# A graph layer, attention and routed experts in one Trainium2 kernel: ScalarE's list reordered, the second norm taken from the vertex rows

## The chip, the cores and the metric

One core of one Trainium2 chip. The metric is the device time of one launch in microseconds (us), the median of several runs. All five engines run lists written out by hand, with semaphores between them; the profile is that of one execution.

## What is computed

For 128 graphs of 128 vertices with 128 features each, in float32, the reference does two residual steps, cut here to what matters:

```python
x = x + gnn(layernorm(x), adj)     # silu(rmsnorm(adj @ ln @ W1 + b1)) @ W2 + b2
x = x + ffn(layernorm(x))          # ffn adds its own input, which is the layer norm
def ffn(x):                        # x is already the layer norm
    h = rmsnorm(x); q, k, v = rope(h @ wq), rope(h @ wk), h @ wv
    x = x + softmax(mask(q @ k / sqrt(32))) @ v @ wo
    flat = rmsnorm(x); two experts of eight for each token
    return x + sum(gate * w2(silu(w1(flat)) * w3(flat)))
```

The second layer norm of a row appears twice: inside `h`, where an RMS norm follows it, and as the residual to which the attention's output is added.

## The kernel before, in words

**Two stages.** The first handles the graphs in 32 groups of four and leaves each token as a row in lists sorted by expert, written by indirect DMAs; the second loads tiles of 128 sorted rows and runs the experts. The change touches only the first stage.

**A pipeline of turns.** `pipelined` gives each engine one list of steps per turn. In turn i a step of stage Z works on group i+1, A on i, B on i-1, C on i-2, D on i-3. Turns -1 to 3 and 31 to 34 are written out, with steps left out where their group does not exist; turns 4 to 30 are a hardware loop. Z is the first layer norm, A the graph network, B the queries, keys, values and scores, C the softmax and the attention's output, D routing and the scatter.

**TensorE's turn** (lines 1024 to 1189): `aggregate` (1032), turns of the probabilities for heads 0 to 2 (1136), `gram_aggregate` (1048), the turn for head 3, `hn_turn` (1100), `attend` (1155), `rsum_turn` (1165), `mean_square` (1053), `keys` (1105), `queries_values` (1110, 1117), `project` (1042), `spread` (1063), `hidden_1` (1074, two products, of which the second waits for `logits_done`), `scores` (1123, 1128), `ranks` (1184), `hidden_2` (1079), `gnn_out` (1084, 1089), which waits for the fourth silu.

**VectorE's turn:** the probabilities' copies out of PSUM for heads 0 and 1 (820), `norm_2` (777), which makes `hn`, the reciprocal of the sums (829), the copy for head 2 (820), `gram_product` (710), `stats_1` (698, 704), `slots` (897, a cast to integers), `ms_out` (716), `yT_out` (836), `ropes_k` (785, 791: the second makes `kT` in two halves, each the sum of two SBUF operands), `gates` (863 to 873), `ropes_q` (798), `x2_out` (764 to 769, which ends with `logits_done`), scaling of hidden chunks 0 and 1 (725), `choose` (844 to 856), maxima of two heads (807), scaling of chunks 2 and 3, the other maxima, `ranked`, `x1_out` (739 to 756).

**ScalarE's turn:** exponentials of heads 0 to 2 (545), `agg_out`, exponentials of head 3, the copy of head 3's probabilities (560), `rsum_widen`, `hnT_out`, `numerators` (599), `flat_out` (593), `rsumT_out` (579), `v_out` (537), `rrms_out` (520), `norm_1` (513), `x2_squares` (586), `ln2_out` (573), four silus (525) over the chunks. Exponentials and silus need different activation tables; each turn has two table loads, at 525 and at 545.

**GpSimd's turn:** `tokens_step` (411), `sums_out` (386, 128x512), `rrms_1` (402), `rstd_1` (391 to 397), `ratio_2` (423 to 428), `add_epsilon` (381, 128x512), `ln_logits_out` (435), eight indirect DMAs of `scatter` (462), `rstd_2` (417), `rrms_2` (442 to 451). SyncE loads the next group when `add_epsilon` has released the adjacency buffer, and stores the sums.

Before the change `ln2`, the residual, is made by ScalarE out of `hn` with a ratio of the two norms' factors, in the same turn as `hn`; `x2_out` uses it a turn later.

Of the kernel before, what the change touches and what calls it, by code (L numbers as in the profile page):

```python
# [8 lines left out]
ALU = mybir.AluOpType  # L9
# [54 lines left out]
def gnn_attention_moe(nc, t):  # L64
    ctx = ExitStack()
    with ctx:
# [78 lines left out]
        ratio_parts = sb("ratio_parts", [128, 2, PER_GROUP])  # L145
        ratio2 = sb("ratio2", [128, PER_GROUP])
        ln2 = sb("ln2", [128, PER_GROUP, DIM])
# [213 lines left out]
        def _(pool):  # L361
# [57 lines left out]
            def ratio_2(b):  # L419

                pool.wait_ge(S("ln_var2_done"), b + 1)
                pool.wait_ge(S("rstd2_done"), b + 1)
                pool.tensor_tensor(ratio_parts[:, 1, :], var2[:, 1, :], rstd2[:], ALU.mult)
                pool.tensor_tensor(ratio_parts[:, 0, :], var2[:, 0, :], minus_half[:], ALU.pow
                                   ).then_inc(S("ratio_parts_done"), 1)
                pool.wait_ge(S("ratio_parts_done"), b + 1)
                pool.wait_ge(S("ln2_done"), b)
                pool.tensor_tensor(ratio2[:], ratio_parts[:, 0, :], ratio_parts[:, 1, :], ALU.mult
                                   ).then_inc(S("ratio2_done"), 1)
# [25 lines left out]
            def scatter(d):  # L455
# [4 lines left out]
                for k in range(CHOICES):  # L460
                    for n in range(PER_GROUP):
# [4 lines left out]
            pipelined(pool, [("D", tokens_step), ("D", sums_out), ("A", rrms_1), ("Z", rstd_1),  # L466
                             ("B", ratio_2), ("Z", add_epsilon), ("B", ln_logits_out), ("D", scatter), ("A", rstd_2),
# [24 lines left out]
        def _(act):  # L492
# [29 lines left out]
            def silus(a):  # L522
                for c in range(GNN_CHUNKS):
                    act.wait_ge(S("scaled_done"), 4 * a + c + 1)
                    act.activation(hid[:, c, :], hid[:, c, :], ACT.Silu, scale=rmsw[:, c:c + 1]  # L525
                                   ).then_inc(S("silu_done"), 1)

# [28 lines left out]
            def probsT_out(c):  # L556

                act.wait_ge(S("pT_psum"), 4 * c + 4)
                act.wait_ge(S("y_psum"), c)
                act.copy(probsT[:, HEADS - 1, :], pb[HEADS][:]).then_inc(S("pT_last_done"), 1)  # L560
# [7 lines left out]
            def ln2_out(b):  # L568
                act.wait_ge(S("ratio2_done"), b + 1)
                act.wait_ge(S("hn_done"), b + 1)  # L570
                act.wait_ge(S("x2_done"), b)
                for n in range(PER_GROUP):
                    last = act.activation(ln2[:, n, :], hn[:, n, :], ACT.Copy, scale=ratio2[:, n:n + 1])
                last.then_inc(S("ln2_done"), 1)
# [21 lines left out]
            def numerators(d):  # L596
# [5 lines left out]
                            ("D", numerators), ("D", flat_out), ("C", rsumT_out), ("B", v_out), ("A", rrms_out), ("Z", norm_1), ("C", x2_squares), ("B", ln2_out),  # L602
                            ("A", silus)], once={1: other_weights})
# [37 lines left out]
        def _(dve):  # L641
# [92 lines left out]
            def x1_out(a):  # L734

                for half in range(2):
                    x1 = x1_of(a, half * COLS // 2, (half + 1) * COLS // 2)
                    dve.wait_ge(S("gnn_psum"), 2 * a + half + 1)
                    dve.tensor_tensor(x1, pa[half][:, 0:COLS // 2], x1, ALU.add).then_inc(S("x1_done"), 1)
                    dve.wait_ge(S("x1_done"), 2 * a + half + 1)  # L740

                    dve.sem_inc(S("x1_seen"), 1)
                    for n in range(2 * half, 2 * half + 2):
                        last = dve.bn_stats(stats2[:, n, :], x1_of(a, n * DIM, (n + 1) * DIM))
                last.then_inc(S("stats2_done"), 1)
                dve.wait_ge(S("stats2_done"), a + 1)
                dve.sem_inc(S("stats2_seen"), 1)
                for n in range(PER_GROUP):
                    last = dve.bn_aggr(mv2[:, n, :], stats2[:, n, :])
                last.then_inc(S("mv2_done"), 1)  # L750

                dve.wait_ge(S("mv2_done"), a + 1)
                dve.wait_ge(S("ratio_parts_done"), a)
                dve.tensor_scalar(var2[:, 1, :], mv2[:, :, 1], 1.0 + RMS_EPS, RMS_EPS * LN_EPS, ALU.mult, ALU.add  # L754
                                  ).then_inc(S("var2_done"), 1)
                dve.tensor_scalar(var2[:, 0, :], mv2[:, :, 1], LN_EPS, None, ALU.add).then_inc(S("ln_var2_done"), 1)
# [15 lines left out]
            def norm_2(b):  # L772
                dve.wait_ge(S("rstd2_done"), b + 1)
                dve.wait_ge(S("hnT_psum"), b)
                dve.wait_ge(S("ln2_done"), b)
# [49 lines left out]
            def probsT_out_2(c):  # L825
# [4 lines left out]
                probsT_out(c, range(2, HEADS - 1))  # L830
# [62 lines left out]
            def slots(d):  # L893
# [5 lines left out]
            pipelined(dve, [("C", probsT_out_1), ("B", norm_2), ("C", probsT_out_2), ("A", gram_product),  # L899
                            ("Z", stats_1), ("D", slots), ("A", ms_out), ("C", yT_out), ("B", ropes_k), ("D", gates),  # L900
# [98 lines left out]
        def _(pe):  # L999
# [94 lines left out]
            def hn_turn(b, c):  # L1094
                pe.wait_ge(S("hn_done"), b + 1)
                if c is not None:

                    pe.wait_ge(S("pT_done"), 3 * c + 1)
# [46 lines left out]
            def attend(c, a):  # L1145
                pe.wait_ge(S("pT_done"), 3 * c + 3)
                pe.wait_ge(S("pT_last_done"), c + 1)
# [205 lines left out]
```

## Time and profile before

| | before |
|---|---|
| median of 3 runs | 1489.41 us (1488.57 to 1491.38) |
| the profiled execution's own time | 1486.98 us |
| its span | 1485.2 us |
| TensorE busy (matmul) | 1356.8 us, 91% |
| VectorE, ScalarE, GpSimd busy | 931.7, 1074.3, 994.4 us |
| the chain that ended last, by engine | TensorE 67%, VectorE 14%, "issue" 10% |

Times inside the span are counted from its start. The median lies 2.4 us above the profiled execution's time. In a timeline a line is a start, a duration, the engine, the source line and the operation; "x4" merges neighbours of one kind; brackets hold the idle time of the engine just ahead and what ended it. Matmuls are pipelined and their ends are modelled, so two of them can overlap in the listing.

### The profile page before, as it was taken

The page shows a single profiled execution, that of the slowest core. Times are in us where ns is not written, and L with a number is a line of the kernel's source. Part 1 is how long each engine was busy: PE and PEld are TensorE (multiplying, and loading weights), DVE is VectorE, ACT ScalarE, POOL GpSimd, SP SyncE. Part 2 cuts the span into 40 slices and gives each one's busy share as a digit, 9 for nine tenths or more (in the row PEclk, how much of TensorE's full clock was granted, in tenths as well). Part 3 has the DMA queues.
Part 4 walks back from the last instruction along what each step waited for, and adds up shares of the span by engine and source line. Part 5 has one row for each costly group of instructions (what it writes and reads, how often), then busy time and mean ns, then how long its engine had stood idle before and what let it go on. Part 6 is the DMA issues. An engine that isn't in the chain of part 4 may idle for free.

```text
span 1485.2 us, 45871 instructions
## 1 busy us (share of the span) xinstructions
PE 1356.8 (91%) x12330; PEld 1119.8 (75%) x12363; DVE 931.7 (63%) x3184; ACT 1074.3 (72%) x2929; POOL 994.4 (67%) x1084
## 2 busy tenths in 40 slices
PE   6999899989989998998999739999999999999997
PEld 4666666666666666666666529999999999999996
DVE  4778787887878788787878734444444444444443
ACT  2687878788787878878787727777777677777774
POOL 2357666676766667676666556777777677776776
PEclk9999999999999999999999959999999999999998
DMA  2711111111111111111110124444444544444443
GB/s 97 242 39 60 47 43 64 43 59 43 60 46 44 63 43 61 43 59 45 45 62 29 36 72 61 64 61 61 64 61 61 74 63 61 63 63 61 62 64 38
DMA packets 124755, 90.13 MB, mean 61 GB/s; under 512 B 17328, under 2 KB 111664, under 8 KB 124464
## 3 DMA queue, kind: packets, MB, share of 16 engines
q0 software_dynamic: 47360, 35.16, 17.2%
q1 hardware_dynamic: 76496, 53.36, 12.3%
q10 hardware_dynamic: 864, 1.19, 0.2%
q8 instruction: 15, 0.25, 0.1%
q14 instruction: 20, 0.16, 0.0%
HBM read 41.88 MB, written 47.78 MB: 60 GB/s over the span
## 4 chain that ended last, share of the span: by engine, by line
PE 67%; DVE 14%; issue 10%; POOL 3%; ACT 3%; DVEq 1%; DMA 1%; SPq 1%; POOLq 0%; ACTq 0%
PE pb L1214 12%; PE pb L1219 11%; PE pa L1089 8%; PE pb L1227 6%; PE pa L1227 6%; PE pb L1128 4%; PE pa L1079 4%; PE pa L1074 2%; PE pb L1155 2%; PE pb L1105 2%; PE pa L1236 2%; PE pa L1053 2%; PE pb L1123 2%; ACT hid L525 2%; DVE hid L725 2%
## 5 line engine op out<-in xcount | busy, mean ns | idle before, releaser
L480 POOL DMA_INDIRECT out<-rope_q,token x272 | 423.5, 1557 | 169.4 <-issue 129.2
L618 ACT ACTIVATE hid<-w13e,attention_pack 128x768 f32 x272 | 254.5, 936 | 143.5 <-issue 134.4
L966 DVE TENSOR_TENSOR probsT<-pb,probsT 128x384 f32<-128x384 f32 x272 | 151.7, 558 | 284.5 <-ACT probsT L633 274.4
L462 POOL DMA_INDIRECT sorted<-rows,slot x256 | 249.4, 974 | 92.6 <-issue 88.0
L1214 PE MATMUL pb<-tokT,hid 128*128 128x128 f32 x1632 | 230.7, 278 | 1.4 <-ACT tokT L625 1.1
L1219 PE MATMUL pb<-tokT,hid 128*128 128x128 f32 x1632 | 227.3, 276 | 0.0
L1214 PEld LDWEIGHTS pb<-tokT,hid 128*128 128x128 f32 x1632 | 204.5, 192 | 6.8 <-issue 4.1
L1219 PEld LDWEIGHTS pb<-tokT,hid 128*128 128x128 f32 x1632 | 204.7, 193 | 0.0
L545 ACT ACTIVATE probs<-pb,neg_max 128x128 f32<-128x128 f32 x512 | 182.7, 407 | 0.7 <-DVE neg_max L807 0.3
L1089 PE MATMUL pa<-gnn_pack,hid 128*128 128x128 f32 x1024 | 122.8, 278 | 15.4 <-ACT hid L525 15.4
L1089 PEld LDWEIGHTS pa<-gnn_pack,hid 128*128 128x128 f32 x1024 | 116.7, 192 | 21.5 <-ACT hid L525 21.5
L633 ACT ACTIVATE probsT<-pb 128x384 f32<-128x384 f32 x272 | 128.3, 472 | 2.0 <-PE pb L1214 2.0
L545 ACT ACTIVATION_READ_ACCUMULATOR probs<-pb,neg_max 128x1 f32 x512 | 125.8, 246 | 0.0
L1227 PE MATMUL pb<-w2e,probsT 128*128 x816 | 113.4, 275 | 0.6 <-issue 0.6
L1227 PE MATMUL pa<-w2e,probsT 128*128 x816 | 113.4, 275 | 0.1
L725 DVE SCALAR_TENSOR_TENSOR hid<-pa,early_pack,rrms_cols 128x512 f32<-128x512 f32 x128 | 95.6, 748 | 26.4 <-PE pa L1074 20.7
L417 POOL TENSOR_TENSOR rstd<-var,minus_half 128x4 f32<-128x4 f32 x32 | 33.3, 1039 | 115.9 <-DVE var L754 115.9
L1227 PEld LDWEIGHTS pb<-w2e,probsT 128*128 128x128 f32 x816 | 101.8, 192 | 0.8 <-issue 0.8
L1227 PEld LDWEIGHTS pa<-w2e,probsT 128*128 128x128 f32 x816 | 101.8, 192 | 0.3 <-issue 0.3
L807 DVE TENSOR_REDUCE neg_max<-pb 128x4 f32<-128x512 f32 x128 | 82.0, 683 | 30.1 <-PE pb L1128 30.1
L537 ACT COPY v<-pb 128x288 f32<-128x288 f32 x32 | 12.8, 399 | 118.0 <-PE pb L1117 118.0
L1136 PEld LDWEIGHTS pb<-early_pack,probs 128*128 128x128 f32 x512 | 56.7, 143 | 45.3 <-ACT probs L545 45.3
(197 smaller groups left out, 2773.3 us busy)
## 6 DMA issues: line engine op xcount, KB each, us to landing
probs<-sorted SPq DMA_DIRECT2D x272, 66.0 KB, 2.0
xs<-in_x SPq DMA_DIRECT2D x32, 256.0 KB
adj_in<-in_adj SPq DMA_DIRECT2D x32, 256.0 KB
out<-xs SPq DMA_DIRECT2D x32, 256.0 KB
out<-rope_q,token POOLq DMA_INDIRECT x272, 3.3
sorted<-rows,slot POOLq DMA_INDIRECT x256, 2.3
w13e<-in_w13e SPq DMA_DIRECT2D x1, 3072.0 KB, 12.4
out<-zero_rows SPq DMA_DIRECT2D x1, 2048.0 KB
```

Of the source, the lines that this page charges most:

```text
L462: pool.indirect_dma_start(t["sorted"][:], bass.IndirectOffsetOnAxis(ap=slot[:, n, k:k + 1], axis=0), rows[:, n, :], None).then_inc(scatter ...
L480: pool.indirect_dma_start(t["out"][:], bass.IndirectOffsetOnAxis(ap=token[:, u:u + 1], axis=0), expert_out[:, u, :], None, compute_op=ALU. ...
L545: last = act.activation(probs[:, h, n * 128:(n + 1) * 128], pb[1 + h][:, n * 128:(n + 1) * 128], ACT.Exp, bias=neg_max[:, h, n:n + 1], acc ...
L618: act.activation(w13[:, u % 2, :], w13e[:, bass.ds(expert, 1), :].rearrange("p e n -> p (e n)"), ACT.Copy, scale=norm2[:, 0:1]).then_inc(S ...
L633: act.activation(act_g[:, u % 2, :], pb[u % 2][:, 0:HID_WIDE], ACT.Silu).then_inc(S("g_done"), 1)
L725: dve.scalar_tensor_tensor(hid[:, c, :], pa[c % 2][:], b1g[:, c:c + 1], rrms_cols[:], ALU.add, ALU.mult).then_inc(S("scaled_done"), 1)
L807: dve.tensor_reduce(neg_max[:, h, :], pb[1 + h][:].rearrange("p (b s) -> p b s", b=4), X_AXIS, ALU.max, negate=True).then_inc(S("max_done" ...
L966: dve.tensor_tensor(hhT[:, u % 2, :], pb[2 + u % 2][:, 0:HID_WIDE], act_g[:, u % 2, :], ALU.mult).then_inc(S("hh_done"), 1)
L1089: last = pe.matmul(pa[n // 2][:, cols(n % 2)], hid[:, c, cols(n)], w2g[:, c, :], start=False, stop=(n % 2 == 1 and c == GNN_CHUNKS - 1))
L1214: last = pe.matmul(pb[u % 2][:, cols(c)], w13[:, u % 2, cols(c)], tokT[:, u % 2, :], start=True, stop=True)
L1219: last = pe.matmul(pb[2 + u % 2][:, cols(c)], w13[:, u % 2, cols(HID_CHUNKS + c)], tokT[:, u % 2, :], start=True, stop=True)
L1227: last = pe.matmul((pb[4], pa[2])[u % 2][:, 0:DIM], hhT[:, u % 2, cols(c)], w2e[:, bass.ds(e, 1), c, :].rearrange("p e n -> p (e n)"), sta ...
```

## The change

ScalarE makes `ln2` a turn later (stage C), straight out of the vertex rows with a scale and a shift for each row, and does so ahead of `norm_1`; `norm_1` now stands ahead of `v_out` and `rrms_out`; the squares stand between two pairs of silus. It also copies head 2's probabilities, which VectorE did. VectorE's `gates` move from behind `ropes_k` to behind `slots`; `norm_2` no longer waits for `ln2`. GpSimd makes the scale and shift (five small operations where there were three), takes `rstd_1` ahead of `rrms_1`, and `add_epsilon` ahead of `ratio_2`. TensorE's order stays; two of its waits count differently.

```diff
@@ -142,8 +142,11 @@
         mv2 = sb("mv2", [128, PER_GROUP, 2])
         var2 = sb("var2", [128, 2, PER_GROUP])
         rstd2 = sb("rstd2", [128, PER_GROUP])
-        ratio_parts = sb("ratio_parts", [128, 2, PER_GROUP])
+        var_rstd2 = sb("var_rstd2", [128, PER_GROUP])
         ratio2 = sb("ratio2", [128, PER_GROUP])
+        ln_rstd2 = sb("ln_rstd2", [128, PER_GROUP])
+        minus_mean2 = sb("minus_mean2", [128, PER_GROUP])
+        ln_shift2 = sb("ln_shift2", [128, PER_GROUP])
         ln2 = sb("ln2", [128, PER_GROUP, DIM])
         hn = sb("hn", [128, PER_GROUP, DIM])
         hnT = sb("hnT", [128, COLS])
@@ -420,13 +423,13 @@
 
                 pool.wait_ge(S("ln_var2_done"), b + 1)
                 pool.wait_ge(S("rstd2_done"), b + 1)
-                pool.tensor_tensor(ratio_parts[:, 1, :], var2[:, 1, :], rstd2[:], ALU.mult)
-                pool.tensor_tensor(ratio_parts[:, 0, :], var2[:, 0, :], minus_half[:], ALU.pow
-                                   ).then_inc(S("ratio_parts_done"), 1)
-                pool.wait_ge(S("ratio_parts_done"), b + 1)
                 pool.wait_ge(S("ln2_done"), b)
-                pool.tensor_tensor(ratio2[:], ratio_parts[:, 0, :], ratio_parts[:, 1, :], ALU.mult
-                                   ).then_inc(S("ratio2_done"), 1)
+                pool.tensor_tensor(var_rstd2[:], var2[:, 1, :], rstd2[:], ALU.mult)
+                pool.tensor_tensor(minus_mean2[:], zeros[:], mv2[:, :, 0], ALU.subtract)
+                pool.tensor_tensor(ln_rstd2[:], var2[:, 0, :], minus_half[:], ALU.pow).then_inc(S("ln_rstd2_done"), 1)
+                pool.wait_ge(S("ln_rstd2_done"), b + 1)
+                pool.tensor_tensor(ln_shift2[:], minus_mean2[:], ln_rstd2[:], ALU.mult)
+                pool.tensor_tensor(ratio2[:], ln_rstd2[:], var_rstd2[:], ALU.mult).then_inc(S("ratio2_done"), 1)
 
             def ln_logits_out(b):
                 pool.wait_ge(S("v_done"), b + 1)
@@ -463,8 +466,8 @@
                                                 bass.IndirectOffsetOnAxis(ap=slot[:, n, k:k + 1], axis=0),
                                                 rows[:, n, :], None).then_inc(scattered[n][k], 16)
 
-            pipelined(pool, [("D", tokens_step), ("D", sums_out), ("A", rrms_1), ("Z", rstd_1),
-                             ("B", ratio_2), ("Z", add_epsilon), ("B", ln_logits_out), ("D", scatter), ("A", rstd_2),
+            pipelined(pool, [("D", tokens_step), ("D", sums_out), ("Z", rstd_1), ("A", rrms_1),
+                             ("Z", add_epsilon), ("B", ratio_2), ("B", ln_logits_out), ("D", scatter), ("A", rstd_2),
                              ("C", rrms_2)],
 
                       [("D", tokens_step), ("D", sums_out), ("B", ratio_2), ("B", ln_logits_out), ("D", scatter), ("C", rrms_2)],
@@ -519,11 +522,17 @@
                 act.wait_ge(S("scaled_done"), 4 * a)
                 act.copy(rrms_cols[:], pb[0][:]).then_inc(S("rrms_cols_done"), 1)
 
-            def silus(a):
-                for c in range(GNN_CHUNKS):
+            def silus(a, chunks):
+                for c in chunks:
                     act.wait_ge(S("scaled_done"), 4 * a + c + 1)
                     act.activation(hid[:, c, :], hid[:, c, :], ACT.Silu, scale=rmsw[:, c:c + 1]
                                    ).then_inc(S("silu_done"), 1)
+
+            def silus_1(a):
+                silus(a, range(2))
+
+            def silus_2(a):
+                silus(a, range(2, GNN_CHUNKS))
 
             def hnT_out(b):
                 act.wait_ge(S("hnT_psum"), b + 1)
@@ -555,9 +564,10 @@
 
             def probsT_out(c):
 
-                act.wait_ge(S("pT_psum"), 4 * c + 4)
                 act.wait_ge(S("y_psum"), c)
-                act.copy(probsT[:, HEADS - 1, :], pb[HEADS][:]).then_inc(S("pT_last_done"), 1)
+                for h in range(2, HEADS):
+                    act.wait_ge(S("pT_psum"), 4 * c + h + 1)
+                    act.copy(probsT[:, h, :], pb[1 + h][:]).then_inc(S("pT_last_done"), 1)
 
             def rsum_widen(c):
                 act.wait_ge(S("rsum_done"), c + 1)
@@ -565,12 +575,12 @@
                 act.copy(rsum_wide[:], rsum[:].unsqueeze(3).to_broadcast([128, PER_GROUP, HEADS, HEAD_DIM])
                          ).then_inc(S("rsum_wide_done"), 1)
 
-            def ln2_out(b):
-                act.wait_ge(S("ratio2_done"), b + 1)
-                act.wait_ge(S("hn_done"), b + 1)
-                act.wait_ge(S("x2_done"), b)
-                for n in range(PER_GROUP):
-                    last = act.activation(ln2[:, n, :], hn[:, n, :], ACT.Copy, scale=ratio2[:, n:n + 1])
+            def ln2_out(c):
+                act.wait_ge(S("ratio2_done"), c + 1)
+                act.wait_ge(S("x2_done"), c)
+                for n in range(PER_GROUP):
+                    last = act.activation(ln2[:, n, :], x1_of(c, n * DIM, (n + 1) * DIM), ACT.Identity,
+                                          scale=ln_rstd2[:, n:n + 1], bias=ln_shift2[:, n:n + 1])
                 last.then_inc(S("ln2_done"), 1)
 
             def rsumT_out(c):
@@ -599,8 +609,8 @@
                 act.activation(numer8[:], exponents[:], ACT.Exp).then_inc(S("numer_done"), 1)
 
             pipelined(act, [("C", exps_1), ("A", agg_out), ("C", exps_2), ("C", probsT_out), ("C", rsum_widen), ("B", hnT_out),
-                            ("D", numerators), ("D", flat_out), ("C", rsumT_out), ("B", v_out), ("A", rrms_out), ("Z", norm_1), ("C", x2_squares), ("B", ln2_out),
-                            ("A", silus)], once={1: other_weights})
+                            ("D", numerators), ("D", flat_out), ("C", rsumT_out), ("C", ln2_out), ("Z", norm_1), ("B", v_out), ("A", rrms_out),
+                            ("A", silus_1), ("C", x2_squares), ("A", silus_2)], once={1: other_weights})
 
 
             act.wait_ge(S("ends_done"), 1)
@@ -744,13 +754,13 @@
                         last = dve.bn_stats(stats2[:, n, :], x1_of(a, n * DIM, (n + 1) * DIM))
                 last.then_inc(S("stats2_done"), 1)
                 dve.wait_ge(S("stats2_done"), a + 1)
+                dve.wait_ge(S("ratio2_done"), a)
                 dve.sem_inc(S("stats2_seen"), 1)
                 for n in range(PER_GROUP):
                     last = dve.bn_aggr(mv2[:, n, :], stats2[:, n, :])
                 last.then_inc(S("mv2_done"), 1)
 
                 dve.wait_ge(S("mv2_done"), a + 1)
-                dve.wait_ge(S("ratio_parts_done"), a)
                 dve.tensor_scalar(var2[:, 1, :], mv2[:, :, 1], 1.0 + RMS_EPS, RMS_EPS * LN_EPS, ALU.mult, ALU.add
                                   ).then_inc(S("var2_done"), 1)
                 dve.tensor_scalar(var2[:, 0, :], mv2[:, :, 1], LN_EPS, None, ALU.add).then_inc(S("ln_var2_done"), 1)
@@ -772,7 +782,6 @@
             def norm_2(b):
                 dve.wait_ge(S("rstd2_done"), b + 1)
                 dve.wait_ge(S("hnT_psum"), b)
-                dve.wait_ge(S("ln2_done"), b)
                 for n in range(PER_GROUP):
                     last = dve.tensor_scalar(hn[:, n, :], x1_of(b, n * DIM, (n + 1) * DIM), mv2[:, n, 0:1],
                                              rstd2[:, n:n + 1], ALU.subtract, ALU.mult)
@@ -822,12 +831,11 @@
             def probsT_out_1(c):
                 probsT_out(c, range(2))
 
-            def probsT_out_2(c):
+            def sums_inverse(c):
 
                 dve.wait_ge(S("probs_done"), 4 * c + 4)
                 dve.wait_ge(S("rsum_wide_done"), c)
                 dve.reciprocal(rsum[:], prob_sums[:]).then_inc(S("rsum_done"), 1)
-                probsT_out(c, range(2, HEADS - 1))
 
             def yT_out(c):
                 dve.wait_ge(S("y_psum"), c + 1)
@@ -896,8 +904,8 @@
                 dve.wait_ge(S("rows_free"), d)
                 dve.tensor_copy(slot[:], slot_f[:]).then_inc(S("slot_done"), 1)
 
-            pipelined(dve, [("C", probsT_out_1), ("B", norm_2), ("C", probsT_out_2), ("A", gram_product),
-                            ("Z", stats_1), ("D", slots), ("A", ms_out), ("C", yT_out), ("B", ropes_k), ("D", gates),
+            pipelined(dve, [("C", probsT_out_1), ("B", norm_2), ("C", sums_inverse), ("A", gram_product),
+                            ("Z", stats_1), ("D", slots), ("D", gates), ("A", ms_out), ("C", yT_out), ("B", ropes_k),
                             ("B", ropes_q), ("C", x2_out), ("A", scale_hid_1), ("C", choose),
                             ("B", maxes_1), ("A", scale_hid_2), ("B", maxes_2), ("C", ranked), ("A", x1_out)],
                       once={0: gram_weights, 1: routing_tables})
@@ -1095,7 +1103,7 @@
                 pe.wait_ge(S("hn_done"), b + 1)
                 if c is not None:
 
-                    pe.wait_ge(S("pT_done"), 3 * c + 1)
+                    pe.wait_ge(S("pT_done"), 2 * c + 1)
                 for n in range(PER_GROUP):
                     last = pe.transpose(pb[1][:, cols(n)], hn[:, n, :], ident[:])
                 last.then_inc(S("hnT_psum"), 1)
@@ -1143,8 +1151,8 @@
                 probs_turn(c, range(3, HEADS))
 
             def attend(c, a):
-                pe.wait_ge(S("pT_done"), 3 * c + 3)
-                pe.wait_ge(S("pT_last_done"), c + 1)
+                pe.wait_ge(S("pT_done"), 2 * c + 2)
+                pe.wait_ge(S("pT_last_done"), 2 * c + 2)
                 pe.wait_ge(S("v_done"), c + 1)
                 pe.wait_ge(S("ranked_done"), c)
                 if a is not None:
```

## Rows read from the trace of the kernel before

**Rows 1.** Source line 386 of GpSimd: register work of the loop's turns, first and last start.

```profile
L386 POOLq FUSED_REGOPS  x27: 52/57/57, 108.6 to 783.9; - x27
```

**Rows 2.** Timeline of TensorE, 540 to 560 us: one turn of the loop.

```profile
540.91 3.84 PE L1089 MATMUL pa<-gnn_pack,hid 128*128 128x128 f32 x32 [0.47 <-ACT hid L525]
...
549.54 0.65 PE L1100 MATMUL pb<-early_pack,hn 128*128 128x128 f32 x4 [0.48 <-DVE hn L777]
550.46 1.08 PE L1155 MATMUL pb<-probsT,v 128*32 128x128 f32 x32 [0.27 <-issue]
...
552.78 1.10 PE L1105 MATMUL pb<-hnT,wk 128*128 128x512 f32 x2
...
554.58 1.02 PE L1110 MATMUL pb<-hnT,wq_rot 128*128 128x512 f32 x2
...
557.26 0.60 PE L1063 MATMUL pb<-early_pack,rrms 128*128 128x128 f32 x4
557.69 1.02 PE L1074 MATMUL pa<-agg,gnn_pack 128*128 128x512 f32 x2
559.04 1.13 PE L1074 MATMUL pa<-agg,gnn_pack 128*128 128x512 f32 x2 [0.32 <-DVE logits L769]
```

**Rows 3.** Timeline of ScalarE in the same turn and the end of the one before.

```profile
533.96 0.30 ACT L586 ACTIVATE x_sq<-x 128x128 f32<-128x128 f32 x1
...
535.55 1.26 ACT L573 ACTIVATE ln<-hn,ratio 128x128 f32<-128x128 f32 x4
536.84 1.28 ACT L525 ACT_TABLE_LOAD   x1
538.13 2.72 ACT L525 ACTIVATE hid<-hid,gnn_pack 128x512 f32<-128x512 f32 x4
...
549.10 0.59 ACT L560 COPY probsT<-pb 128x512 f32<-128x512 f32 x1 [0.75 <-PE pb L1136]
...
556.48 0.40 ACT L537 COPY v<-pb 128x288 f32<-128x288 f32 x1 [3.73 <-PE pb L1117]
```

**Rows 4.** Timeline of VectorE in the same turn.

```profile
549.49 0.62 DVE L820 COPY probsT<-pb 128x512 f32<-128x512 f32 x1
...
552.03 0.14 DVE L897 CAST slot<-slot_f 128x8 int32<-128x8 f32 x1
552.96 0.28 DVE L716 TENSOR_SCALAR ms<-pa,ms_least,ms_base 128x4 f32<-128x4 f32 x1 [0.79 <-PE pa L1053]
...
553.92 0.69 DVE L785 TENSOR_TENSOR rope_k<-pb,attention_pack 128x512 f32<-128x512 f32 x1
554.64 1.39 DVE L791 TENSOR_TENSOR kT<-rope_k 64x512 f32<-64x512 f32 x2
...
556.87 1.29 DVE L798 TENSOR_TENSOR rope_q<-pb,attention_pack 128x512 f32<-128x512 f32 x2
558.07 0.55 DVE L764 TENSOR_TENSOR x<-pa,ln 128x384 f32<-128x384 f32 x1
```

**Rows 5.** Timeline of GpSimd in the same turn.

```profile
550.41 1.29 POOL L386 TENSOR_TENSOR xs<-xs,x 128x512 f32 x1
553.32 1.02 POOL L402 TENSOR_TENSOR rrms<-ms,minus_half 128x4 f32<-128x4 f32 x1 [1.62 <-DVE ms L716]
554.31 0.20 POOL L391 TENSOR_TENSOR var<-mv,ln_eps 128x4 f32<-128x4 f32 x1
...
554.74 1.46 POOL L395 TENSOR_TENSOR rstd<-var,minus_half 128x4 f32<-128x4 f32 x1
...
557.91 1.27 POOL L381 TENSOR_TENSOR adj_eps<-adj_in,eps_ident 128x512 f32<-128x512 f32 x1
```

**Rows 6.** Timeline of VectorE in the next to last turn of the stage.

```profile
855.97 1.14 DVE L897 CAST slot<-slot_f 128x8 int32<-128x8 f32 x1 [3.69 <-POOL rows L411]
```

**Rows 7.** Timeline of GpSimd in the next to last turn of the stage.

```profile
855.81 1.26 POOL L386 TENSOR_TENSOR xs<-xs,x 128x512 f32<-128x512 f32 x1
...
860.07 1.05 POOL L462 DMA_INDIRECT sorted<-rows,slot  x1 [2.99 <-DVE rows L873]
```

## Prediction, made before the changed kernel was run

> **What bounds the kernel now.** I read the engines' busy times first (TensorE 91%), then the loop's turns, then one turn engine by engine. The loop runs 27 equal turns of (783.9 - 108.6) / 26 = 25.97 us [rows 1], so a change of 0.1 us in a turn is worth 2.7 us. TensorE has most of each turn, and its remaining gaps are waits [rows 2]. Three matter here. `attend` starts 0.92 after `hn_turn`, whose four transposes take about 0.5: it waits for the last copy of the probabilities. The second product of `hidden_1` starts 1.35 after the first, where such products follow each other in 0.90 ((554.58 - 552.78) / 2, unstalled): it waits for `logits_done`. The products of line 1089 wait for the fourth silu. In VectorE's rows the reader is to see what makes the logits late: `rope_k` 553.92 (released by the end of `keys`, 552.78 + 1.10), the two halves of `kT` to 556.03, 0.84 of gates, `rope_q` 556.87, `x2` 558.07, and 0.97 later the product at 559.04 [rows 2, 4]. From there to the end of the turn the order of the work does not change: scores, maxima, scaling, silus.
>
> **What the change does, part by part.** All times are those of the turn in the rows.
>
> *Head 2's copy.* VectorE's copy ends at 549.49 + 0.62 = 550.11, ScalarE's copy of head 3 at 549.10 + 0.59 = 549.69 [rows 3, 4]. ScalarE idles 0.75 ahead of its copy, which holds one more of 0.59; head 3 is not delayed. `attend` then waits only for 549.69 and for its own place behind `hn_turn` (549.54 + 0.49 = 550.03). Bounds: 0 (if the 0.27 labelled issue is the sequencer's own) to 0.43; I take 0.43, since VectorE's copy ends after both other conditions. `keys`, and with it `rope_k` and `kT`, move by the same: `kT` at 554.21 instead of 554.64. VectorE gets to `slots` 0.55 earlier, at 551.48.
>
> *Gates.* They take 556.87 - (554.64 + 1.39) = 0.84 out of the chain from `kT` to the logits. Behind `slots` they fill the 0.79 that VectorE idles ahead of `ms_out` [rows 4]; if that cover failed, they would cost what sticks out. Their numerators are made by ScalarE before 551, in both orders.
>
> *ScalarE's list.* `ln2` (four passes, 1.26 in the old form, a little more with a shift) and `norm_1` move into the 3.73 that ScalarE idles ahead of `v` [rows 3]; `norm_1` waits for GpSimd's `rstd_1`, and behind it `v_out`, `rrms_out` and TensorE's `spread` would wait. `rstd_1` now stands right behind `sums_out`, which ends at 551.70; it takes 0.43 to its power, 1.02 for that (the length of the other power, where nothing hinders it) and 0.23: done at 553.38, before ScalarE needs it (about 554.3). So 0, covered. The silus no longer have norm, squares and `ln2` ahead of them; but the fourth silu, 538.13 + 3 x 0.68 = 540.17 to 540.85, was also held by the scaling of its chunk, so the chain scores, maxima, scaling, silu keeps its length, and this part alone is worth 0. It matters only in that ScalarE would otherwise bind once TensorE is earlier.
>
> *GpSimd's order.* This is the part that can spoil the gain. `rrms_1` follows at 553.38 and takes 0.99 to the next start; `add_epsilon` (128x512, 1.27) then starts at 554.37 instead of 557.91 [rows 5], into `kT`. Before, the power of `rstd_1` stood there: issued at 554.74, 0.10 after `kT`, it took 1.46 instead of 1.02, so it got its operands at 555.18, 0.54 after `kT`'s start, between the two halves. So `kT`, with two SBUF operands, holds GpSimd off for the reading of a half. The other direction shows in the last turns: the cast of `slots`, 0.14 in the loop, took 1.14 and ended at 857.11, right behind `sums_out` (855.81 + 1.26 = 857.07) [rows 4, 6, 7]. So a 128x512 operation of GpSimd holds VectorE off to 0.10 before its end. No row shows such an operation against `kT` itself. Bounds: nothing (the second half passes, as it passed the power) to the full hold. I take the hold, because `adj_eps` reads during all of its 1.27, as `sums_out` does, and the power reads four columns: `adj_eps` waits until 554.21 + 0.54 = 554.75, runs to 556.02, and the second half, due at 554.90, starts at 555.92: 1.02 late.
>
> The Trainium skill (SBUF — State Buffer, SBUF: two separate sides) states that VectorE and GpSimd share one pair of ports under an exclusive lock: whichever starts first holds it for its whole instruction, and a VectorE operation with two SBUF inputs contends with a GpSimd operation that reads SBUF. This rule speaks against the change. The cast agrees with it (1.14); the power does not quite, since `kT`'s second half (555.33 to 556.03) was not lengthened while that power ran on to 556.20. By the letter of the rule the power of `rrms_1` would also hold `kT`'s first half to about 554.3, and the turn's gain would be some 0.1 smaller.
>
> *The rest.* Five small GpSimd operations for three (0.4 more) and the scatter's start lie in GpSimd's slack; its loads for SyncE go out earlier. The transfers and their number are unchanged. `slots`, now at 551.48, can be held by `sums_out` to 551.6; `ms_out` waits until 552.5 anyway.
>
> **The sum.** `kT` 554.21, its end 554.21 + 1.39 + 1.02 = 556.62, `x2` 1.20 later (556.87 to 558.07) at 557.82, the second product 0.97 later at 558.79 instead of 559.04: 0.25 a turn, 27 x 0.25 = 6.8 us. Written-out turns with all stages: 0, as head 3's copy rules `attend` there. Filling: `rstd_1` ahead of `rrms_1` lengthens the first turn, where nothing covers it, by 0 to 2 (its length); I take 0.7, since it overlaps the mean square. Draining: the gates no longer stand behind `yT`, and the scatter at 860.07 (idle 2.99, released by them) can start behind a cast ending 857.11, gates of 0.84 and 0.77 of issue, 858.7: 1.4; in the turn ahead of it the logits come 0.8 earlier, and the scatter with them: together 2.2. Sum: -6.8 + 0.7 - 2.2 = -8.3. The profiled execution took 1486.98 (span 1485.2 and 1.8 around it): 1478.7. It lies 2.4 below the median of 1489.41; against that median the forecast is 1481.
>
> **Rivals.** A run can tell about 0.2% (3 us) from no change.
>
> 1. *The half passes* (0.24). `adj_eps` does not hold `kT`, or comes 0.5 later, behind the second half. Then the logits come in time, the second product starts 0.90 after the first, at 557.69 - 0.43 + 0.90 = 558.16: 0.88 a turn, 23.8 us, with 1.3 in three written-out turns and 1.5 from the ends: 1463. For it: `kT` passed the power. Against it: the cast.
> 2. *`adj_eps` comes first* (0.13). If `attend` gains under 0.27, `kT` is due after 554.37 and its first half is held to 554.37 + 1.27 - 0.10 = 555.54; the product comes 0.97 + 1.20 + 1.39 later, 559.10: 0.06 later than now, +1.6 a run, less 1.5 from the ends: 1489.5, no change.
> 3. *The squares need the other table* (0.07). No row shows a square between silus. If the exponentials' table has to return for them, two more loads of 1.28 go between the second and the third silu, where about 3.8 are free for squares of 1.59 (533.96 to 535.55) [rows 3]: 0.35 late, 27 x 0.35 = 9.5: 1490. The Trainium skill (ScalarE: Activation LUTs, Table sets: the hidden batching unit) says to do all of one table set before the next, and puts a switch at about 2.66 us with its drain; the rows show 1.28 and the silu 0.01 behind it, so the drain is left out here.
> 4. *The values wait for the norm* (0.06), the slower side. If `rstd_1` were done only where it is now, at 554.74 + 1.46 + 0.2 = 556.4, `norm_1` (at least 1.26) would end at 557.7, `v` at 558.1, `spread` would start at 558.15 instead of 557.26, and the second product, 0.43 + 0.90 behind it, at 559.48: 0.44 later, +12, less 1.5: 1500. It decides once `rstd_1` comes after about 555.7; the order of GpSimd puts it at 553.4.
>
> **How the numbers follow.** The forecast has 0.50. Its own range, 1475 to 1486, comes from an `attend` that gains 0.3 to 0.43 and ends worth 0 to 4. The range takes in rivals 1, 2 and 3: 1460 to 1491; outside are rival 4 and the tails. Faster: 0.45 of the forecast's case and rival 1, 0.69. Same: the forecast's small end 0.05, rival 2, most of rival 3: 0.23. Slower: rival 4 and the rest of 3: 0.08.
>
> **What would show it.** In the changed profile: turns of about 25.7; `attend` some 0.5 after `hn_turn`; `kT` 2.4 in all instead of 1.39, ending just after `adj_eps`; no gates ahead of `rope_q`; the second product still waiting for the logits; two table loads a turn. Turns of 25.1 and `kT` at 1.39 mean rival 1; `adj_eps` ahead of a late first half rival 2; four loads rival 3; `v` behind a late `norm_1` rival 4. I am wrong as well if `attend` still starts 0.9 after `hn_turn`.

## The result and the profile after

| | before | after |
|---|---|---|
| median of the runs, us | 1489.41 (1488.57 to 1491.38, 11 runs) | 1486.01 (1483.82 to 1487.02, 11 runs) |
| ratio, 95% interval | | 0.9973, 0.9964 to 0.9982 |
| profiled execution, us (span) | 1486.98 (1485.2) | 1486.08 (1484.3) |

The change gains 3.4 us (2.7 to 5.4 by the interval) where 8 were forecast. The two profiled executions stand only 0.9 apart; the filling, below, shows a good part of the reason.

The register work of the loop's turns, as [rows 1]: (784.8 - 111.4) / 26 = 25.90 us a turn instead of 25.97.

```profile
L389 POOLq FUSED_REGOPS  x27: 52/57/57, 111.4 to 784.8; - x27
```

Timeline of TensorE, to be laid on [rows 2] by subtracting 1.50:

```profile
542.41 0.82 PE L1097 MATMUL pa<-gnn_pack,hid 128*128 128x128 f32 x5 [0.47 <-ACT hid L528]
...
551.12 0.66 PE L1108 MATMUL pb<-early_pack,hn 128*128 128x128 f32 x4 [0.56 <-DVE hn L786]
551.70 1.08 PE L1163 MATMUL pb<-probsT,v 128*32 128x128 f32 x32
...
558.93 1.02 PE L1082 MATMUL pa<-agg,gnn_pack 128*128 128x512 f32 x2
560.45 1.13 PE L1082 MATMUL pa<-agg,gnn_pack 128*128 128x512 f32 x2 [0.49 <-DVE logits L779]
```

`attend` follows `hn_turn` by 0.58 instead of 0.92, and yet the second product of `hidden_1` still waits for the logits: 18.04 behind the start of `gnn_out` (its first product of line 1097, 1089 before) instead of 18.13. These 0.09 are the gain of this turn; over the settled turns of the loop it is 0.08 (25.89 instead of 25.97).

Timeline of VectorE, as [rows 4]; behind it that of GpSimd, as [rows 5]:

```profile
555.16 0.69 DVE L794 TENSOR_TENSOR rope_k<-pb,attention_pack 128x512 f32<-128x512 f32 x1
555.89 2.37 DVE L800 TENSOR_TENSOR kT<-rope_k 64x512 f32<-64x512 f32 x2
558.28 1.29 DVE L807 TENSOR_TENSOR rope_q<-pb,attention_pack 128x512 f32<-128x512 f32 x2
559.49 0.55 DVE L774 TENSOR_TENSOR x<-pa,ln 128x384 f32<-128x384 f32 x1
```

```profile
554.97 1.01 POOL L405 TENSOR_TENSOR rrms<-ms,minus_half 128x4 f32<-128x4 f32 x1
555.94 1.76 POOL L384 TENSOR_TENSOR adj_eps<-adj_in,eps_ident 128x512 f32<-128x512 f32 x1
557.66 0.65 POOL L427 TENSOR_TENSOR var_rstd<-var,rstd 128x4 f32<-128x4 f32 x1
```

The gates no longer stand between `kT` and `rope_q`. In their place `kT` takes 2.37 instead of 1.39. `adj_eps` starts 0.05 behind `kT` and takes 1.76 instead of 1.27: held by the first half for 0.49, then it holds the second. The two halves by `kT`'s own line (minimum, median, maximum in ns):

```profile
L800 DVE TENSOR_TENSOR kT<-rope_k x64: 686/689/1673, 39.9 to 839.2; 64x512 f32<-64x512 f32 x64
```

Timeline of ScalarE, as [rows 3]: the values' copy no longer has 3.73 of idle time ahead of it but 0.47, there is one table load between the copy of the mean square and the silus, the squares run in silu's table, and the last two silus wait 1.95 for VectorE.

```profile
554.05 1.65 ACT L582 ACTIVATE ln<-xs,ln_shift,ln_rstd 128x128 f32 x4
555.61 1.64 ACT L516 ACTIVATE ln<-xs,shift,rstd 128x128 f32 x4
557.72 0.40 ACT L546 COPY v<-pb 128x288 f32<-128x288 f32 x1 [0.47 <-PE pb L1125]
559.13 0.58 ACT L523 COPY rrms_cols<-pb 128x512 f32<-128x512 f32 x1 [1.02 <-PE pb L1071]
559.74 1.28 ACT L528 ACT_TABLE_LOAD   x1
561.09 0.72 ACT L528 ACTIVATE hid<-hid,gnn_pack 128x512 f32<-128x512 f32 x1
...
563.03 0.29 ACT L596 ACTIVATE x_sq<-x 128x128 f32<-128x128 f32 x1
...
566.66 1.58 ACT L528 ACTIVATE hid<-hid,gnn_pack 128x512 f32<-128x512 f32 x2 [1.95 <-DVE hid L735]
```

**Over the whole run** the start of `gnn_out` in a turn is a good mark. Against the kernel before it stands 1.73 later in turn 0 (28.47, 26.74), 2.24 in turn 1, 2.44 in turn 2 and 2.51 in turn 3 (102.15, 99.64). Then 27 turns bring it from 2.51 to 0.71 (801.29, 800.58): 1.80, or 0.067 each, as the first two of them lose 0.19 together. Turn 31 is 0.57 shorter and the draining after it 1.38: the first product of the expert stage stands at 883.87 instead of 885.11. In the draining the cast of the slots is held by `sums_out` as in [rows 6], and the scatter follows the sums' start by 2.88 instead of 4.26 [rows 7]:

```profile
856.16 1.26 POOL L389 TENSOR_TENSOR xs<-xs,x 128x512 f32<-128x512 f32 x1
859.04 1.05 POOL L465 DMA_INDIRECT sorted<-rows,slot  x1 [1.61 <-DVE rows L881]
```

### The profile page after: what moved, and what is told of

Its sections match the earlier page's. It is cut to its first block, busy times and chain, and to the rows that moved or that the text cites. A ratio compares the mean times of both kernels' runs of the same rounds, so it can differ in the third digit from the quotient of the medians.

```text
span 1484.3 us, 45925 instructions
## 1 busy us (share of the span) xinstructions
PE 1358.7 (92%) x12362; PEld 1120.1 (75%) x12363; DVE 944.7 (64%) x3152; ACT 1106.6 (75%) x2961; POOL 1018.5 (69%) x1148
## 4 chain that ended last, share of the span: by engine, by line
PE 72%; DVE 10%; issue 9%; POOL 3%; ACT 3%; DMA 1%; DVEq 1%; SPq 1%; POOLq 0%; ACTq 0%
PE pb L1222 12%; PE pb L1227 11%; PE pa L1097 8%; PE pb L1235 6%; PE pa L1235 6%; PE pb L1136 4%; PE pa L1087 4%; PE pa L1082 3%; PE pb L1144 3%; DVE rope_q L807 2%; PE pb L1163 2%; PE pb L1113 2%; PE pa L1244 2%; PE pb L1131 2%; DVE hid L735 2%
## 5 line engine op out<-in xcount | busy, mean ns | idle before, releaser
L528 ACT ACTIVATE hid<-hid,gnn_pack 128x512 f32<-128x512 f32 x128 | 92.3, 722 | 89.9 <-DVE hid L735 83.9
```

## The experiments

Starting points are the kernel after, unless the edit says otherwise. Kernels with one run are read by their trace's turns; their time is given beside it.

**1. add_epsilon behind the ratio.**

```
-("Z", add_epsilon), ("B", ratio_2), ("B", ln_logits_out),
+("B", ratio_2), ("Z", add_epsilon), ("B", ln_logits_out),
```

> The changed kernel with one thing undone: GpSimd's add_epsilon stands behind ratio_2 again (rstd_1 stays ahead of rrms_1). Theory (the second half of kT pays for add_epsilon): kT is back at 1.39 in all instead of 2.37, the logits come 0.8 earlier, the second product of hidden_1 follows the first in 0.90 instead of 1.52, so a turn is 0.6 shorter, 25.27 instead of 25.89, and the run about 17 us shorter, 1469. Rival (the hold is covered: something else, TensorE's own list or ScalarE, ends the turn at nearly the same time): kT is back at 1.39, but the turn stays within 0.1 of 25.89 and the run at 1484 to 1487.

Measured: 1463.77 us (1462.56 to 1465.45), ratio to before 0.9832 (0.9819 to 0.9845); turns of 25.12. TensorE, VectorE and GpSimd in one turn (`gnn_out` at 428.08):

```profile
444.60 1.88 PE L1082 MATMUL pa<-agg,gnn_pack 128*128 128x512 f32 x4
...
441.56 1.39 DVE L800 TENSOR_TENSOR kT<-rope_k 64x512 f32<-64x512 f32 x2
...
444.37 0.56 DVE L774 TENSOR_TENSOR x<-pa,ln 128x384 f32<-128x384 f32 x1
...
441.62 0.69 POOL L427 TENSOR_TENSOR var_rstd<-var,rstd 128x4 f32<-128x4 f32 x1
442.26 0.74 POOL L428 TENSOR_TENSOR minus_mean<-zeros,mv 128x4 f32<-128x4 f32 x1
...
444.34 1.27 POOL L384 TENSOR_TENSOR adj_eps<-adj_in,eps_ident 128x512 f32<-128x512 f32 x1
```

`kT` is back at 1.39, both products of `hidden_1` run without a wait, and one swapped pair in GpSimd's list is worth 22 us. The turn is 0.77 shorter, where 0.6 was expected: from the first product of `hidden_1` to the mask's products (line 1131) it is 1.72 instead of 2.48, while the theory had counted only the 0.62 between the two products. In its time this is the case of rival 1, which had 1463. Four-column operations that land on `kT` are held themselves (0.69, 0.74 instead of 0.20), and `kT` is not.

**2. GpSimd's order alone.** The kernel before, with only the new order of its list:

```
-("A", rrms_1), ("Z", rstd_1), ("B", ratio_2), ("Z", add_epsilon),
+("Z", rstd_1), ("A", rrms_1), ("Z", add_epsilon), ("B", ratio_2),
```

> The kernel before with one thing of the change alone: GpSimd's order rstd_1, rrms_1, add_epsilon, ratio_2. Theory: add_epsilon is issued at 0.2 after kT's start, waits for the reading of its first half, and holds the second by 1.0; nothing pays that back here, so a turn is 26.95 instead of 25.97 and the run 26 us longer and up to 2 for the filling turns, 1515 to 1518. Rival (the hold needs the changed kernel's other orders, or is covered in the kernel before): turn 25.97 and 1489 to 1492.

Measured: turns of 26.95 (425.61 to 452.56), 1516.1 us. VectorE, then TensorE:

```profile
439.35 2.37 DVE L791 TENSOR_TENSOR kT<-rope_k 64x512 f32<-64x512 f32 x2
```

```profile
444.72 1.13 PE L1074 MATMUL pa<-agg,gnn_pack 128*128 128x512 f32 x2 [1.29 <-DVE logits L769]
```

`kT` takes 2.37, and the logits come 1.29 late instead of 0.32 [rows 2]. So this part of the change alone costs 0.98 a turn; the others pay for it.

**3. The ratio's wait at the top of x1_out.** The change set a wait between VectorE's statistics and their aggregation.

```
 def x1_out(a):
+    dve.wait_ge(S("ratio2_done"), a)
...
-    dve.wait_ge(S("ratio2_done"), a)
     dve.sem_inc(S("stats2_seen"), 1)
```

> The changed kernel with the wait for ratio2 in x1_out moved from between the second half's statistics and their aggregation to the top of the step, where VectorE idles 1.1 for TensorE. Theory (this wait is what makes hn_turn 0.08 later within the turn than before): the aggregation's idle time is back at 0.15 from 0.18, hn_turn comes 0.05 to 0.08 earlier, a turn is 25.82 and the run 1.4 to 2.2 us shorter. Rival (those 0.08 have another cause): turn 25.89, run unchanged.

Measured: 1484.18 us (1483.0 to 1487.43, 10 runs), ratio 0.9972 (0.9962 to 0.9982), which the times can't tell from the change's own 0.9973. In the trace `hn_turn` starts 8.68 behind `gnn_out` (420.72, 412.04) instead of 8.71, and the turns are 25.85 and 25.86. So 0.03 go with the wait's move, where the theory expected a turn of 25.82. That they are the wait's own is not shown: experiment 6 keeps the wait where the change put it, and its `hn_turn` starts 8.68 behind `gnn_out` as well.

**4. The gates back behind ropes_k.**

```
-("D", slots), ("D", gates), ("A", ms_out), ("C", yT_out), ("B", ropes_k),
+("D", slots), ("A", ms_out), ("C", yT_out), ("B", ropes_k), ("D", gates),
```

> The changed kernel with VectorE's gates back behind ropes_k. Theory (the gates were on the path to the logits and are now in the idle time ahead of ms_out): the turn gets their 0.84 back, 26.72, and the run 23 us longer, 1508. Rival (with kT held, the gates could stand behind it for nothing): turn 25.89, run unchanged.

Measured: turns of 26.67 (424.02 to 450.69), 1511.43 us. The gates' move is worth 0.78 a turn.

**5. TensorE's early waits ahead of the wait for the norm.** `early_waits` holds those for `pT_done`, `v_done`, `ranked_done` and `rrms_cols_done`.

```
 def hn_turn(b, c, a):
+    if c is not None:
+        early_waits(c, a)
     pe.wait_ge(S("hn_done"), b + 1)
...
 def attend(c, a, b):
+    if b is None:
+        early_waits(c, a)
     pe.wait_ge(S("pT_last_done"), 2 * c + 2)
```

> Four of the five waits that TensorE works off between the transposes of norm 2 and the products of the attention are met long before; here they stand ahead of the wait for the norm, where TensorE stands still anyway. Theory (the 0.58 between the two, where 0.49 was forecast, are the sequencer working off waits): the weight load's gap of 0.17 falls to about 0.05, the attention's products start about 0.46 behind the transposes, the turn takes about 25.77 instead of 25.89, the run about 1483. Rival (the 0.58 are the transposes themselves): still 0.58, turn 25.89, run 1486.

Measured: turns of 25.88, 1484.85 us in its one run. The rows of TensorE and of its weight loads:

```profile
448.12 0.63 PE L1114 MATMUL pb<-early_pack,hn 128*128 128x128 f32 x4 [0.58 <-DVE hn L786]
448.68 1.08 PE L1165 MATMUL pb<-probsT,v 128*32 128x128 f32 x32
...
448.68 0.81 PEld L1165 LDWEIGHTS pb<-probsT,v 128*32 128x32 f32 x32 [0.17 <-issue]
```

The gap of 0.17 ahead of the weights stays. The theory fell: four waits that are met long before cost 0.02 between them, and the 0.17 has another cause. The fifth wait, for ScalarE's last copy, is not likely to be it either: in the kernel after that copy ends at 551.17, 0.53 ahead of `attend`'s weights (551.70), where in the kernel before they followed VectorE's copy (549.49 + 0.62) by 0.32. The cause stays open. ScalarE in the kernel after, then the weights of `attend` after and before:

```profile
550.59 0.58 ACT L570 COPY probsT<-pb 128x512 f32<-128x512 f32 x1 [0.27 <-PE pb L1144]
```

```profile
551.70 0.81 PEld L1163 LDWEIGHTS pb<-probsT,v 128*32 128x32 f32 x32 [0.17 <-issue]
```

```profile
550.43 0.84 PEld L1155 LDWEIGHTS pb<-probsT,v 128*32 128x32 f32 x32 [0.48 <-issue]
```

**6. The third head's copy back on VectorE** (ScalarE's step, then VectorE's).

```
-for h in range(2, HEADS):
-    act.wait_ge(S("pT_psum"), 4 * c + h + 1)
-    act.copy(probsT[:, h, :], pb[1 + h][:])
+act.wait_ge(S("pT_psum"), 4 * c + 4)
+act.copy(probsT[:, HEADS - 1, :], pb[HEADS][:])
...
 dve.reciprocal(rsum[:], prob_sums[:])
+probsT_out(c, range(2, HEADS - 1))
```

> The copy of the third head's transposed probabilities goes back behind the reciprocal on VectorE; all else is the changed kernel. Theory (taking it off VectorE brought attend forward, and that alone brought kT's start forward): attend about 0.92 behind the transposes instead of 0.58, kT's start 0.3 later against the turn's start, the turn about 26.2, the run about 1495. Rival (VectorE's own list sets kT's start, so attend's time is worth nothing): turn 25.89, run 1486.

Measured: turns of 26.20, 1492.96 us. `attend` starts 0.92 behind the transposes (450.21, 451.13), and the turn is 0.31 longer: the copy's move is worth what `attend` gains, less the 0.03 by which `hn_turn` is earlier here.

**7. The first turns in the old order.** In the first three passes of the filling alone (GpSimd's list, then ScalarE's):

```
+first_steps=[("A", rrms_1), ("Z", rstd_1), ("Z", add_epsilon), ("B", ratio_2),
+             ("B", ln_logits_out), ("A", rstd_2)]
...
+first_steps=[("A", agg_out), ("B", hnT_out), ("B", v_out), ("A", rrms_out),
+             ("Z", norm_1), ("A", silus_1), ("A", silus_2)]
```

> In the three first passes of the written-out filling GpSimd has the mean square's power ahead of the first norm's, and ScalarE has norm 1 behind the copies of the values and of the mean square, as the kernel before; the loop and the draining are the changed kernel's. Theory (the 2.5 lost in the filling come from these two orders): the GNN products of turn 0 start near 26.8 instead of 28.47 and those of turn 3 near 99.9 instead of 102.15, the loop's turn stays 25.89, the run falls by 2 to 2.5, to about 1483.8 (0.996 of the kernel before). Rival (the hidden products of turn 0 ran slower for a reason of their own, and only the 0.57 of the mean square's power comes from the order): turn 0 at about 27.9, run about 1485.3.

Measured: 1485.01 us (1483.65 to 1486.4, 8 runs), ratio 0.9972 (0.9961 to 0.9982). The times can't tell it from the change. Turn 0 starts its `gnn_out` at 26.77, as the theory had it (but 8, with the same order there, at 27.49), and then turn 1 takes 24.22 instead of 23.01, so that turn 3 stands at 101.67 instead of 99.9. The theory is half wrong, and the profiles side by side show where. Turn 0 and turn 1, from TensorE's timeline of each kernel whose two lists are both old or both new there:

| kernel | order of the first turns | start of `spread`, turn 0 | four products of `hidden_1`, turn 0 | two of `keys`, turn 1 | `gnn_out`, turn 0 | from there to turn 1's |
|---|---|---|---|---|---|---|
| before | old | 19.33 | 2.93 | 1.10 | 26.74 | 22.50 |
| 7 | old | 19.19 | 3.11 | 2.06 | 26.77 | 24.22 |
| 8 | old | 19.05 | 3.62 | 1.10 | 27.49 | 22.51 |
| after | new | 19.90 | 3.62 | 1.10 | 28.47 | 23.01 |
| 3 | new | 19.84 | 3.62 | 1.10 | 28.03 | 22.98 |
| 4 | new | 20.09 | 3.45 | 1.86 | 28.01 | 24.22 |
| 5 | new | 19.78 | 3.62 | 1.51 | 27.88 | 24.23 |
| 6 | new | 19.88 | 2.94 | 1.10 | 27.30 | 23.01 |
| 1 | new | 20.15 | 3.09 | 2.05 | 27.72 | 24.21 |

The order decides two things: `spread` comes some 0.6 later (TensorE waits 2.32 ahead of it instead of 1.63), and turn 1 takes 23.0 instead of 22.5 where `keys` ran at 1.10 (9, below, with GpSimd's new order and ScalarE's old list, takes 22.51, so that it is norm 1's place). The pace of the products does not follow the order: 2.93 to 3.62 occur with either. Nor does it follow what the kernels do: up to `gnn_out` of turn 0 all kernels marked new run the same steps, and their four products take 2.94 to 3.62. The profile before had the quickest of them, that of the change the slowest: 0.69 in `hidden_1`, and 0.56 in `hidden_2` (2.64, 2.08).

Turn 1 of the kernel after, where the order costs its 0.5 (GpSimd, then ScalarE, then TensorE):

```profile
39.98 0.67 POOL L400 TENSOR_TENSOR shift<-minus_mean,rstd 128x4 f32<-128x4 f32 x1
...
40.69 1.65 ACT L516 ACTIVATE ln<-xs,shift,rstd 128x128 f32<-128x128 f32 x4 [2.95 <-POOL shift L400]
...
42.24 0.38 ACT L546 COPY v<-pb 128x288 f32<-128x288 f32 x1
...
42.77 0.62 PE L1071 MATMUL pb<-early_pack,rrms 128*128 128x128 f32 x4 [1.06 <-ACT v L546]
```

This is rival 4, in the one turn where GpSimd is late: norm 1 waits for the shift, the values' copy stands behind it, and `spread` waits 1.06 for the copy (0.58 before).

**8. Orders of 1, 3, 5 and 7 together.**

> add_epsilon behind the ratio, the ratio's wait at the top of x1_out, TensorE's early waits ahead of the wait for the norm, and the first turns in the old order, all in one. If the parts add: 1463.8 less 2.2 for the filling, less 27 turns of 0.12 and 0.03, about 1457.5, turn about 24.97. If in the shorter turn something else sets kT or the second product: no lower than 1461 to 1464, turn 25.1.

Measured: 1462.44 us (1461.52 to 1463.26), ratio to before 0.9819 (0.9805 to 0.9832); turns of 25.08. This is the lowest median, 1.8% below the kernel before; the times do not tell it from kernel 1, whose interval overlaps. Against kernel 1 the turn gains 0.04, as 3 and 5 gave it, 0.03 and 0.01; the sum expected had counted 0.12 for 5.

**9 and 10. ScalarE's old list.** The kernel before, with the copy on ScalarE, the gates behind the slots and GpSimd's new order (9), or the order of experiment 1 (10). ScalarE's list, the second norm from `hn` and the ratio stay old.

> The kernel before with three parts of the change: head 2's copy on ScalarE, the gates behind the slots, GpSimd's order rstd_1, rrms_1, add_epsilon, ratio_2. ScalarE's list, the second norm from hn, and the ratio's three operations stay old. By the rows of before, ScalarE's old list ends its fourth silu 8.96 behind the start of the mean square's copy (557.89 to 566.85); in the changed kernel that copy starts at 559.13 and the fourth silu ends at 568.24, 9.11 behind it. Theory (ScalarE's list is worth 0 in the turn as it is): turn 25.8 to 25.9, run 1484 to 1487. Rival (the list brought part of the gain): turn over 25.95, run over 1488.

> As the run before, but with add_epsilon behind ratio_2. With ScalarE's new list this order gave a turn of 25.12, in which the mean square's copy started at about 442.0 and the fourth silu ended at 450.4, 8.35 behind it. The old list needs 8.96. Theory (the new list is what lets the shorter turn through): the old list binds, turn 25.12 + 0.6 = 25.7, run about 1479. Rival (the list is worth 0 there too): turn 25.1, run about 1463.

Measured: 9 has turns of 25.86 ((799.34 - 101.04) / 27) and 1482.16 us; 10 has 25.50 (433.70 to 459.20) and 1475.93 us. (The expectation's 8.35 for kernel 1 is right; in the turn shown there it runs from 444.80 to 453.15.) ScalarE in a turn of 10:

```profile
450.39 0.58 ACT L520 COPY rrms_cols<-pb 128x512 f32<-128x512 f32 x1 [1.01 <-PE pb L1063]
450.87 1.65 ACT L513 ACTIVATE ln<-xs,shift,rstd 128x128 f32 x4
...
454.01 1.26 ACT L574 ACTIVATE ln<-hn,ratio 128x128 f32<-128x128 f32 x4
455.29 1.28 ACT L525 ACT_TABLE_LOAD   x1
456.59 2.56 ACT L525 ACTIVATE hid<-hid,gnn_pack 128x512 f32<-128x512 f32 x4
```

Without the new list the change as it stands loses nothing (25.86 against 25.89): the copy, the gates and GpSimd's order alone give its turn, and the one run of 9 stood beside 1487.73 for the kernel before. With `add_epsilon` out of the way, the old list ends its fourth silu 8.76 behind the copy of the mean square (the four run closer together, 2.56, than the 2.72 of [rows 3] from which 8.96 was worked out), and it binds: 25.50 instead of 25.12. So the new list, with the norm from the vertex rows that belongs to it, is worth 0.38 a turn, but only in the shorter turn.

## Why the prediction missed, step by step

**What held.** `adj_eps` slips between `kT`'s halves and holds the second: 0.98 measured, 1.02 forecast, and 1 shows by its absence that this is the limit. The start of the second half follows the reading of `adj_eps`: 555.89 + 2.37 - 0.69 = 557.57, 0.13 before `adj_eps` ends, where 0.10 was taken from the cast. The rule of the Trainium skill (SBUF — State Buffer, SBUF: two separate sides), that of two such operations the first holds the shared ports to its end, agrees with this 128x512 addition to these 0.13, and not with the four-column power of the kernel before: there `kT`'s second half ran from 555.33 to 556.03, not lengthened, while the power went on to 556.20 [rows 4, 5]. In the kernel after the power of `rrms_1` ends at 555.98, only 0.09 into `kT`'s first half, which is too little to show a hold of either kind. The gates are worth 0.78 (0.84 forecast), ScalarE's list 0 in this turn. Rival 1 is out (2.37), and rival 2 only just: its condition, an `attend` that gains under 0.27, was met, and `kT` started at 554.39 in the time of [rows 4], behind the 554.37 at which `adj_eps` was due; but `adj_eps` was late as well and started at 554.44. That `kT`'s first half came first, by 0.05, was luck. Rival 3 is out (two table loads a turn, squares between the silus), and rival 4 is out in the loop.

**What failed: the gain of `attend`.** The prediction took 0.43 and called 0.3 the small end. `kT` starts 13.48 behind `gnn_out` instead of 13.73: 0.25. Two terms make up the missing 0.18. `attend` follows `hn_turn` by 0.58, not by the 0.49 that was taken for its four transposes; experiment 5 shows that four of its five waits are not the reason. And `hn_turn` itself comes 0.08 later, which the prediction didn't have at all: 0.03 go away with the wait in front of the aggregation (3), but also with the copy back on VectorE (6); kernel 9, which has neither that wait nor the new list, has 8.67 where the kernel before has 8.63. Where these hundredths come from stays open. From 0.25 the sum goes on as forecast: less 0.98, plus 0.84, gives 0.11 at `x2` (0.08 measured) and 0.09 at the second product instead of 0.25. A gain of a quarter microsecond was the difference of two terms near 1, so an error of 0.18 in one of them took two thirds of it: 27 x 0.067 = 1.8 us, not 6.8.

**What was mis-sized: the filling.** Forecast 0.7, bounds 0 to 2; the profiles show 2.51. Of this the order is some 0.57 in turn 0 and 0.5 in turn 1 (7, and the table), which is the term that the forecast had at 0.7, and 0.2 comes in turn 2, whose `kT` is held but which has no gates to move; with `adj_eps` behind the ratio turn 2 takes 24.72 instead of 25.33 (1). The other 1.2 is the pace of TensorE in the two profiled executions. As equal steps run at different paces in the table, it is taken here for no part of the change; no second profile of either kernel is there to show it. The prediction saw turn 0 and not turn 1, because rival 4 was worked out for the loop alone.

**The draining** was forecast at 2.2 and gave 0.57 + 1.38 = 1.95: the scatter came 1.38 earlier against its sums (1.4 forecast), the turn ahead of it 0.57 (0.8 forecast).

**The whole.** By these terms, without the pace, 1.8 + 1.95 less some 1.3 is 2.5 us of gain; the medians show 3.4, and 2.7 is the interval's small end, so that some tenths are left unexplained. The range's lower end had a slip of its own: by the bounds that the prediction names, a turn's gain of 0.25 and ends worth 4, it is 1489.4 - 6.8 - 4 = 1478.6, not 1475. That the kernel before was profiled 2.4 under its own median would fit a quick filling; the timed runs have no trace to show it.

## What to carry to other kernels

Where a change moves a long GpSimd operation, ask which VectorE operation with two SBUF operands it will meet, and put it behind that one: here the meeting cost `kT` 0.98 and the turn 0.77, and swapping two neighbours in a list gave more than six times what the change itself did (1486.01 - 1463.77 against 3.4). A gain that is the small difference of two large terms needs each of them to a tenth: spacings are better taken from the pair of instructions in question than from a like pair elsewhere. An order that is covered in the steady loop has to be priced again in the first turns, where the engine that feeds it is late.

## What was not expected of the hardware

TensorE's pace in the filling differs between profiles that run the same steps there. In turn 0 the profile of the change shows the first two products of `hidden_1` 1.65 apart, by the scalings that wait for them, where in experiment 6 they are 0.97 apart (VectorE; first the kernel after, then 6):

```profile
22.82 0.75 DVE L735 SCALAR_TENSOR_TENSOR hid<-pa,early_pack,rrms_cols 128x512 f32<-128x512 f32 x1 [4.92 <-PE pa L1082]
...
24.47 0.75 DVE L735 SCALAR_TENSOR_TENSOR hid<-pa,early_pack,rrms_cols 128x512 f32<-128x512 f32 x1 [0.90 <-PE pa L1082]
```

```profile
22.80 0.75 DVE L734 SCALAR_TENSOR_TENSOR hid<-pa,early_pack,rrms_cols 128x512 f32<-128x512 f32 x1 [4.92 <-PE pa L1082]
23.77 0.75 DVE L734 SCALAR_TENSOR_TENSOR hid<-pa,early_pack,rrms_cols 128x512 f32<-128x512 f32 x1 [0.21 <-PE pa L1082]
```

The granted clock of that stretch is 1.00 in both, so the column doesn't show this pace (3.62 for four products that take 1.88 in turn 1); TensorE had stood idle 2.32 and 2.33 ahead of it, so that doesn't tell the two apart either. In turn 1 of experiment 1 the column does show it: stretches with sum, busy times of the engines, then the granted clock.

```profile
36.00:38.00 2.00, 2.00 (x13) 1.67 (x12) 1.71 (x10) 0.59 (x1) 0.20 (x1) 0.79 0.00 0
38.00:40.00 2.00, 2.00 (x3) 0.67 (x2) 0.48 (x1) 0.51 (x2) 1.90 (x4) 0.50 0.00 0
```

0.50 is the lower of the clock's two levels, 1.2 GHz, and `keys` takes 2.05 there instead of 1.10. In the 2 us ahead, from 34 to 36, TensorE was busy for 0.89; in experiment 6 it was for 0.88, and the clock stayed at 1.00 and `keys` at 1.10. What sets the pace in one profile and not in the other is open, and so is whether it changes from execution to execution of one kernel, as each was profiled once; between these profiles the filling's marks move by 1 to 2 us for this alone.
